# Attention and expert kernel on eight cores: two projections and two evictions lead each quad, and xn is made and transposed later

### What does this kernel compute?

```python
def attention(x, cond):                     # 16 query heads, 8 key heads, 128 wide, twice: self and cross
    ln = LN(x)
    q  = LN_head(fp8(ln / q_in)  @ wq);   k  = LN_head(fp8(ln / k_in) @ wk);  v = fp8(ln / v_in) @ wv
    qx = LN_head(fp8(ln / qx_in) @ wqx);  kx, vx = split(cond @ w_kv_x);      kx = LN_head(kx)
    cat = concat(gqa(q, k, v), gqa(qx, kx, vx))
    return fp8(cat / smooth) @ wproj * scale

def experts(x):                             # 8 experts of 176, the best two per token, and a shared one of 352
    w = top2(softmax(x @ gate_w.T))
    return sum_e w[e] * (silu(x @ w1[e]) * (x @ w3[e]) @ w2[e]) + shared(x)

x = x + attention(layernorm(x), cond)
x = x + experts(layernorm(x))
```

### What does the change do?

TensorE now projects blocks 0 and 1 before it transposes block 0 of the quad before, and project 2 stands between transposes 0 and 1. ScalarE evicts raw 0 and raw 1 first, then transposed block 0, then raw 2, then transposed blocks 1 and 2. For quads (0, 1) and (0, 2), ScalarE evicts raw 0 and raw 1 at the end of the step before, ahead of its own share of that step's normalising. In step (t, 3), VectorE makes `xn` after the statistics of blocks 0 and 1 and no longer ahead of them, TensorE transposes it after the scores and no longer ahead of the transposed probabilities, and ScalarE evicts it after the transposed probabilities.

```diff
@@ -67,6 +67,9 @@
 TANH_AT_LAST = UP_AT_LAST
 GATE_AT_LAST = {(0, "early"): (0,), (0, "mid"): (1, 2), (0, "late"): (3,), (1, "early"): (4,), (1, "mid"): (5,), (1, "late"): (6,)}
 DOWN_AT_LAST = {(1, "early"): (0, 1), (1, "mid"): (2,), (1, "late"): (3,), (2, "late"): (4,), (3, "end"): (5, 6)}
+
+
+EVICTED_AHEAD = ((0, 1), (0, 2))
 
 DEPTH = 4
 
@@ -553,11 +556,23 @@
                                    bias=vec[:, ln + 1:ln + 2]).then_inc(qkT_ready, 1)
 
 
+                def evict(tn, jn, blk):
+                    tf, jf = back(tn, jn, 2)
+                    act.wait_ge(proj_done, by(16, tn, 4 * jn + blk + 1))
+                    act.wait_ge(qk_transposed, by(12, tf, 3 * jf + blk + 1))
+                    act.activation(raw[:, jn % 2, 4 * blk:4 * blk + 4, :].rearrange("p a b -> p (a b)"),
+                                   bank[P_BANK[blk % 2]][:, :], ACT.Copy).then_inc(raw_ready, 1)
+
                 def evac_raw(blk):
-                    act.wait_ge(proj_done, by(16, t, 4 * j + blk + 1))
-                    act.wait_ge(qk_transposed, by(12, t2, 3 * j2 + blk + 1))
-                    act.activation(raw[:, b, 4 * blk:4 * blk + 4, :].rearrange("p a b -> p (a b)"),
-                                   bank[P_BANK[blk % 2]][:, :], ACT.Copy).then_inc(raw_ready, 1)
+                    if not ((t, j) in EVICTED_AHEAD and blk < 2):
+                        evict(t, j, blk)
+
+
+                def evict_ahead():
+                    tn, jn = back(t, j, -1)
+                    if (tn, jn) in EVICTED_AHEAD:
+                        for blk in range(2):
+                            evict(tn, jn, blk)
 
 
                 def evac_values():
@@ -613,14 +628,14 @@
 
                 if has(t, j):
                     evac_raw(0)
+                if has(t, j):
+                    evac_raw(1)
                 if has(t1, j1):
                     evac_T(0)
                 if has(t, j):
-                    evac_raw(1)
+                    evac_raw(2)
                 if has(t1, j1):
                     evac_T(1)
-                if has(t, j):
-                    evac_raw(2)
                 if (t, j) == (0, 0):
                     first_halves(5, first_others, (TV, TX))
                 if has(t1, j1):
@@ -629,17 +644,17 @@
                     spread_out(1)
                 tanh("early")
 
+
+                if has(t2, j2):
+                    act.wait_ge(p_transposed, by(4, t2, j2 + 1))
+                    t3, j3 = back(t, j, 3)
+                    act.wait_ge(pv_done, by(4, t3, j3 + 1))
+                    act.activation(pT[:, :, :].rearrange("p g n -> p (g n)"), bank[T_BANK[1]][:, :], ACT.Copy).then_inc(pT_ready, 1)
                 if ffn(t - 1) and j == 3:
                     act.wait_ge(xn_transposed, by(1, t - 1, 1))
                     act.wait_ge(up_done, by(NU, t - 3, NU))
                     act.activation(xnT[:, (t - 1) % 2, :, :].rearrange("p c n -> p (c n)"), bank[T_BANK[0]][:, 0:H],
                                    ACT.Copy).then_inc(xnT_ready, 1)
-
-                if has(t2, j2):
-                    act.wait_ge(p_transposed, by(4, t2, j2 + 1))
-                    t3, j3 = back(t, j, 3)
-                    act.wait_ge(pv_done, by(4, t3, j3 + 1))
-                    act.activation(pT[:, :, :].rearrange("p g n -> p (g n)"), bank[T_BANK[1]][:, :], ACT.Copy).then_inc(pT_ready, 1)
 
                 if (t, j) == (-1, 2):
                     act.wait_ge(z_transposed, 1)
@@ -707,6 +722,7 @@
                     spread_out(3)
                 if j > 0:
                     scale_cat(1)
+                evict_ahead()
                 if has(t, j):
 
                     act.wait_ge(rstd_step, by(44, t, 11 * j + 11))
@@ -1040,10 +1056,6 @@
                 rank_before()
                 binade()
 
-                if routing:
-                    dve.wait_ge(ln2_pow, by(2, f, 2))
-                    dve.wait_ge(xn_transposed, by(1, f - 1, 1))
-                    dve.tensor_scalar(xn[:, :], x1[:, :], f_mv[:, 0:1], f_r[:, :], ALU.subtract, ALU.mult).then_inc(ln2_step, 1)
                 rank_ahead()
                 magic()
                 rank_sum()
@@ -1054,6 +1066,10 @@
                 head_stats(1)
                 if j > 0:
                     pull()
+                if routing:
+                    dve.wait_ge(ln2_pow, by(2, f, 2))
+                    dve.wait_ge(xn_transposed, by(1, f - 1, 1))
+                    dve.tensor_scalar(xn[:, :], x1[:, :], f_mv[:, 0:1], f_r[:, :], ALU.subtract, ALU.mult).then_inc(ln2_step, 1)
                 head_stats(2)
                 if (t, j) == (0, 0):
                     first_values()
@@ -1358,22 +1374,17 @@
                     project(0)
                 if (t, j) == (0, 0):
                     keep_busy(6)
+                if has(t, j):
+                    project(1)
                 if has(t1, j1):
                     transpose_qk(0)
                 if has(t, j):
-                    project(1)
+                    project(2)
                 if has(t1, j1):
                     transpose_qk(1)
-                if has(t, j):
-                    project(2)
                 if has(t1, j1):
                     transpose_qk(2)
                 feed("early")
-                if ffn(t - 1) and j == 3:
-                    pe.wait_ge(ln2_step, by(3, t - 1, 3))
-                    pe.wait_ge(combs_ready, by(NB, t - 2, NB))
-                    pe.wait_ge(qkT_ready, by(12, t1, 3 * j1 + 3))
-                    transposes(T_BANK[0], lambda i: xn[:, i * P:i * P + P], 2).then_inc(xn_transposed, 1)
                 if has(t2, j2):
                     pe.wait_ge(p_ready, by(4, t2, j2 + 1))
                     pe.wait_ge(qkT_ready, by(12, t1, 3 * j1 + 2))
@@ -1390,6 +1401,11 @@
                                                         qkT[:, 4 + 2 * g + bt, 64 * h:64 * h + 64],
                                                         qkT[:, g, 64 * bt:64 * bt + 64], start=True, stop=True)
                     last.then_inc(scores_done, 1)
+                if ffn(t - 1) and j == 3:
+                    pe.wait_ge(ln2_step, by(3, t - 1, 3))
+                    pe.wait_ge(combs_ready, by(NB, t - 2, NB))
+                    pe.wait_ge(qkT_ready, by(12, t1, 3 * j1 + 3))
+                    transposes(T_BANK[0], lambda i: xn[:, i * P:i * P + P], 2).then_inc(xn_transposed, 1)
                 if has(t + 1) and j == 2:
                     pe.wait_ge(ln1_step, by(3, t + 1, 3))
                     pe.wait_ge(qkT_ready, by(12, t1, 3 * j1 + 3))
```

### What does the profiler show before the change?

The page is one execution under the profiler, slowest core; times in us unless marked ns, Lnnn a source line. Parts: engine busy times, 40 slices in busy tenths (PEclk is TensorE's granted clock), DMA queues, the critical chain, the costliest instruction groups (busy, mean ns, idle before and its releaser), DMA issues.

```text
span 280.9 us, 6356 instructions; the slowest of 8 cores (278.3 to 280.9 us)
## 1 busy us (share of the span) xinstructions
PE 249.0 (89%) x2107; PEld 185.6 (66%) x2107; DVE 222.5 (79%) x721; ACT 174.5 (62%) x418; POOL 162.0 (58%) x333
## 2 busy tenths in 40 slices
PE   2856788798888789999999989999999979999996
PEld 2634454465545456867777757779776759998995
DVE  6874589979989899998887999997848697676431
ACT  2547679577597958693856776867619586511320
POOL 6556986759495755865847194919485552232131
PEclk9999999979999999999999999999999999999999
DMA  5999999994000200000000001000000000000000
GB/s 72 172 172 238 240 266 229 208 274 124 2 0 1 60 1 2 0 2 1 4 0 2 19 0 41 0 4 4 1 2 19 0 21 2 1 2 1 19 2 19
DMA packets 6896, 15.63 MB, mean 56 GB/s; under 512 B 1424, under 2 KB 3568, under 8 KB 6736
## 3 DMA queue, kind: packets, MB, share of 16 engines
q0 software_dynamic: 2304, 5.24, 12.5%
q1 hardware_dynamic: 4560, 9.99, 11.9%
HBM read 19.60 MB, written 0.52 MB: 72 GB/s over the span
## 4 chain that ended last, share of the span: by engine, by line
PE 51%; DVE 23%; POOL 8%; ACT 7%; issue 6%; DMA 4%; POOLq 0%; ACTq 0%; DVEq 0%
PE bank L1304 16%; PE bank L1316 8%; DVE stats L849 6%; PE bank L1257 6%; PE bank L1266 6%; PE bank L1224 4%; PE bank L1389 3%; PE bank L1278 3%; DMA w_attn<-in_w_blocks 3%; PE bank L1437 3%; ACT raw L714 2%; DVE raw L859 2%; ACT raw L559 2%; POOL rstd L492 2%; DVE xp L795 2%
## 5 line engine op out<-in xcount | busy, mean ns | idle before, releaser
L1266 PE MATMUL bank<-w_attn,xp 128*128 128x512 f16 x192 | 50.3, 385 | 8.2 <-DVE xp L795 4.8
L1304 PE MATMUL bank<-xnT,w_up 128*128 128x128 f32 x448 | 55.2, 277 | 0.1
L1304 PEld LDWEIGHTS bank<-xnT,w_up 128*128 128x128 f32 x448 | 52.3, 192 | 1.7 <-DVE gu L892 0.6
L456 POOL TENSOR_TENSOR act_ff<-gu,combs 128x256 f32<-128x256 f32 x28 | 21.3, 768 | 48.8 <-DVE gu L892 36.6
L849 DVE BATCH_NORM_STATS2 stats<-raw 128x6 f32<-128x128 f32 x192 | 41.2, 277 | 8.2 <-ACT raw L559 8.2
L598 ACT ACTIVATE cat<-bank,inv_smooth 128x128 bf16<-128x128 f32 x128 | 35.7, 384 | 5.3 <-PE bank L1278 5.3
L1224 PEld LDWEIGHTS bank<-ident,raw 128*128 128x128 f32 x192 | 22.7, 144 | 24.1 <-DVE raw L859 8.8
L551 ACT ACTIVATE qkT<-bank,vec,ln_scale 128x512 f32<-128x512 f32 x48 | 38.1, 794 | 0.4 <-PE bank L1224 0.2
L1224 PE MATMUL bank<-ident,raw 128*128 128x128 f32 x192 | 30.7, 284 | 7.0 <-ACT raw L714 3.9
L498 POOL TENSOR_SCALAR raw<-raw,rstd,shift 128x128 f32<-128x128 f32 x64 | 32.2, 515 | 1.7
L559 ACT ACTIVATE raw<-bank 128x512 f32<-128x512 f32 x48 | 29.2, 608 | 5.5 <-PE bank L1266 2.9
(11 more groups left out here) (137 smaller groups left out, 461.9 us busy)
## 6 DMA issues: line engine op xcount, KB each, us to landing
w_attn<-in_w_blocks POOLq DMA_DIRECT2D x12, 256.0 KB, 12.2
w_kv<-in_kv_blocks SPq DMA_DIRECT2D x4, 512.0 KB, 10.4
w_proj<-in_proj_blocks POOLq DMA_DIRECT2D x4, 512.0 KB, 15.9
w_up<-in_w1T SPq DMA_DIRECT2D x1, 1760.0 KB, 10.8
w_up<-in_w3T SPq DMA_DIRECT2D x1, 1760.0 KB, 22.3
w_down<-in_w SPq DMA_DIRECT2D x1, 1664.0 KB, 32.1
xin<-in_x SPq DMA_DIRECT2D x4, 128.0 KB, 5.7
cin<-in_cond SPq DMA_DIRECT2D x4, 128.0 KB, 4.8
```

The costliest lines, as they stand in the source:

```text
L1266: last = nc.tensor.matmul(dst, xp[:, ty, part, c, :], w_attn[:, i, c, :], start=(c == 0 and part == 0), stop=(c == KC - 1 and part == 1))
L1304: last = nc.tensor.matmul(dst, w_up[:, w, c, at:at + P], xnT[:, fu % 2, c, :], start=(c == 0), stop=(c == KC - 1))
```

### How long did it take before?

| | before |
|---|---|
| median of 3 runs | 283.02 us (282.07 to 307.9) |
| profiled execution, its own time | 282.58 us |
| its span, slowest core (all eight: 278.3 to 280.9) | 280.9 us |
| TensorE matmul busy | 249.0 us (89%) |
| VectorE busy | 222.5 us (79%) |
| ScalarE busy | 174.5 us (62%) |
| GpSimd busy | 162.0 us (58%) |
| chain of waits, by engine | PE 51%, DVE 23%, POOL 8%, ACT 7%, issue 6%, DMA 4% |

### Faster or slower?

About level: a run takes 0.35% more time than it did.

The changed kernel takes 283.41 us (median of 20 runs) and the kernel before 282.69 us (20 runs beside them): ratio 1.0035, 95% interval 1.002 to 1.005. It is slower by a third of a per cent. (Where the cores of one die ran at a lower clock for much of an execution, that execution is left out of every ratio and count here, but not of the two medians.) The profiled execution took 284.03 us, with a span of 282.3 us on its slowest core.

The account below looks back on a forecast made before the run. VectorE was taken to set the pace in the first tiles and TensorE once the expert part is fed in. Gains of 2.3 and 0.5 less 0.8 us made 2.0 us of 283.0: 281.0 us, between 278.0 and 283.6.

Parts of the forecast that it names:

- the forecast's 0.8 us of new waits: Loss term: xn is made two blocks of statistics later and TensorE may reach its transposes first; perhaps 0.8 us comes back.
- VectorE sets the pace in the first part and its waits for evicted projections are what counts; 2.3 us come back.: First tiles: of VectorE's 8.2 us in nine waits, a quarter to a third comes back through earlier evictions, 2.3 us.
- TensorE's 6.8 us of waits for normalised heads can nearly all be covered by the projection that now stands ahead.: First tiles: a 1.03 us projection ahead of both transposes covers nearly all these waits, but alone is not worth 6.8 us.
- In the second part, where TensorE is full, the change finds little.: Once the expert part is fed in, TensorE is busy 20.00 of 20 us, leaving little idle time to fill.
- Making xn later gives 0.5 us.: Hides part of VectorE's 2.4 us of waits for xn's factor, only where VectorE has the lead: 0.5 us.
- The hole of 1.60 us ahead of xn mostly moves to the scores.: On TensorE the transposed probabilities slip into the hole, but the scores need the same last eviction; counted as nothing.
- The strongest way to the other side: late xn and late normalising.: xn about 1 us late in four tiles, normalising behind two evictions delaying transposes: 286 us; over 2% slower, chance 0.03.

### Why was the prediction wrong?

The forecast was 281.0 us, 2.0 us faster. Measured were 283.41 us, and 0.35% slower than before (0.2 to 0.5%). The time lies inside the range, near its upper end, and that is luck: the direction was wrong. A gain did come, but of the two losses that ate it the sum had one at nothing and the other far too small.

Up to the start of the expert part, 103 us, the change won 1.5 us on a core that keeps its clock (86.4 to 84.9 us, counted from project 3 of step (0, 0) at 17 us to project 0 of step (2, 0)), and two losses took more than that back on the slowest core. The first, which nothing in the forecast stood for, is the granted clock of TensorE: the change makes cores with two 3.4 us stretches of half clock common, 34 of 152 against 12 of 264 before, and near 25 us, in the profiles, 14 of 32 cores of the kernels with the new order and open holes against none of 32 of the others. Such cores take 281.4 us (median), those with one 279.9 and those with none 278.7, and the metric is the slowest of eight. With small idle matmuls in TensorE's two holes near 25 us no core of 96 had two, and the kernel took 281.82 us, ratio 0.9978 to before. The second, of which the forecast's 0.8 us of new waits took in only those for xn, is waits of TensorE's projections for evictions: with the old order of the head from 54 us on, the kernel took 281.77 us, ratio 0.9969. Take away either, and the change makes the kernel faster; with both it is slower.

- *VectorE sets the pace in the first part and its waits for evicted projections are what counts; 2.3 us come back.* The place was right and the size high: 1.5 us up to the expert part. Without the two pairs of evictions ahead it was 0.6 us (85.9 us), so they made 0.9 us of it. The 8.2 us came from a core whose clock had fallen at 56.6 us; on one that kept it the same wait was 6.3 us, and it fell to 3.5 us. Of these 2.8 us VectorE gave back 1.9 us, as it then waited longer for the scores (1.5 us of that ahead of 104 us). Its waits for both, core 1 before and core 5 after:

```profile
DVE stats L849 <- ACT raw L559: 6.3, 7, 2.9
...
DVE smax L1080 <- PE bank L1389: 4.1, 5, 1.1
```

```profile
DVE smax L1096 <- PE bank L1400: 6.0, 6, 1.7
...
DVE stats L865 <- ACT raw L563: 3.5, 2, 2.0
```

- *TensorE's 6.8 us of waits for normalised heads can nearly all be covered by the projection that now stands ahead.* This step failed. On an undisturbed core they fell from 6.7 to 2.9 us, but waits of projections for evictions rose from 0.6 to 5.8 us: project 1 for the eviction of the values (1.7 us, 0.6 of it there before) and project 2 for that of raw 0 (4.1 us). Nor were the 6.7 us all in the first part: 2.1 us of them, in four places, lie behind 103 us. I counted what a moved projection hides and left out what it waits for. Two PSUM banks for four blocks mean that each projection needs an eviction, and ScalarE's list was no shorter.
- *In the second part, where TensorE is full, the change finds little.* It lost 0.85 us there (174.95 to 175.8 us), by the same new waits: 0.24 and 0.53 us in step (2, 1), where one of 0.42 us had been. With the old head order from 54 us on this part was back at 174.9 us.
- *Making xn later gives 0.5 us.* Alone it cost 0.5 us by the traces, and moved the time by nothing that can be measured (0.9994, 0.9977 to 1.0012). VectorE's wait for its factor shrank from 2.4 to 1.1 us (three waits of 0.44 us went, of which only the first is ahead of the expert part, and the last, 1.06 us at 250 us, stayed), but TensorE waited 1.14 us for xn instead (0.96 us in the whole change). That wait was in the sum, at 0.8 us for all new waits together.
- *The hole of 1.60 us ahead of xn mostly moves to the scores.* That it would not close was right, the place was not: with the xn part alone it became 0.39 us ahead of the transposed probabilities, 0.48 us ahead of the scores and 1.14 us ahead of xn, where TensorE now waits for VectorE.
- *The strongest way to the other side: late xn and late normalising.* Wrong mechanism: late xn alone left the time where it was (0.9994), and the evictions put ahead of the normalising won 0.9 us on a core that keeps its clock. The clock was in neither the sum nor the rivals, though the page before had it: one digit 7 in the row of granted clock, and cores 0 and 4, the slowest of eight, at 0.994.

Why does the clock fall? Before, TensorE waited 1.17, 0.91 and 1.50 us in step (0, 1), more than the 0.19, 0.91 and 1.09 us after. But before, a projection stood between each two of these waits. In the changed order all projections of the head come first, and from 22.5 us to the scores at 25.9 us TensorE has eight transposes and two holes. Here are the 3.4 us of this step in which TensorE is least busy, on cores that kept their clock: before (core 1), changed (core 5), changed without the evictions ahead (core 5), and, at the changed kernel's place, changed with fillers (core 0). Behind the comma stands the busy time of TensorE, then of its weight loads, VectorE, ScalarE and GpSimd, then the granted clock, the DMA share and GB/s.

```profile
19.30:22.70 3.40, 1.52 (x8) 0.78 (x8) 1.09 (x4) 1.64 (x5) 3.21 (x6) 1.00 1.07 255
```

```profile
22.50:25.90 3.40, 1.32 (x10) 0.88 (x10) 1.24 (x6) 3.31 (x7) 2.57 (x9) 1.00 1.06 260
```

```profile
20.90:24.30 3.40, 1.15 (x8) 0.56 (x7) 0.76 (x4) 2.92 (x7) 3.01 (x9) 1.00 1.03 236
```

```profile
22.10:25.50 3.40, 3.40 (x32) 3.31 (x32) 1.23 (x6) 3.30 (x7) 2.57 (x10) 1.00 1.06 243
```

The busy time goes 1.52, 1.32, 1.15 and 3.40 us, and the profiles have 0, 4, 5 and 0 of eight cores that fall near 25 us. And core 2 of the changed kernel while its clock is at half:

```profile
25.60:29.00 3.40, 3.40 (x29) 2.00 (x24) 1.55 (x3) 0.83 (x2) 3.24 (x6) 0.51 1.09 235
```

The change lowered TensorE's waits in this step in sum and made its thinnest stretch thinner. That filling it removes the falls there is shown. The busy time alone does not explain a fall: near 103 us the thinnest 3.4 us are 1.53 to 1.55 us busy in every kernel here, the one before too, and the clock fell there on 1 of 8 cores before, 2 of 8 with the change and 4 of 8 with the fillers. Nor is it shown why some cores fall and others with the same timeline do not: cores 5 and 7 kept their clock with the same waits. No run here tells what sets them apart. The Trainium skill, "TensorE: Matmul & The Clock Gate", section "A second HAM failure mode: psum-queue depth-cycling", tells of a kernel whose frequent short pauses between groups of matmuls, as banks are cycled, are enough to swing the clock between its two levels. This trace agrees in that no long pause was needed: the pauses ahead of the falls near 25 us were 0.91 us and 1.1 us long, and the granted clock behind them was 0.51.

A third loss is real on some cores and does not set the time, the late input: the change brings VectorE to the input of tile 2 1.3 us earlier, and on some cores it is not there yet. With it queued ahead of the expert weights the cores without a stretch of half clock took 277.95 us, against 278.75 us in the kernel before. The kernel's time did not move with it (ratio 1.004), as the slowest core was one with two stretches in 7 of 8 executions.

### What carries over to other kernels?

When an order is changed to fill an engine's waits, list for every moved instruction what it waits for itself, above all the eviction of the PSUM bank that it writes, and not only what it covers. On several cores with a gated clock, look at the spread of the cores first: the slowest core can be the one whose clock fell (here in 15 of 19 executions it had two stretches), so how the idle time is spread on TensorE can count for more than its sum. A handful of idle matmuls in a hole is a cheap test of that (here 13 of them, 0.4 us spent and 1.6 us of 283.4 gained).

### What did the runs show of the hardware that was not expected?

- A stretch of half clock lasts 3.4 us, or 6.8 us where the thin stretch ahead of it is longer (the changed kernel without evictions ahead, four of eight cores). Near 25 us it begins in or within 1.3 us behind a wait of TensorE of 0.9 to 2.2 us, none of them long.
- With the two holes near 25 us filled, none of eight profiled cores had a stretch of half clock there, but four still had one near 103 us.
- Its cost hangs on what it slows: 1.3 us near 25 us, 1.7 us at the start of the expert part in the new order, and 1.0 us there in the old one (1.35 us in the kernel before).
- The cores of one chip run one program with the same waits to 0.1 us where no DMA is waited for, and still some fall and some don't. The share of cores with two stretches went from 5% (12 of 264) to 22% (34 of 152) by an order of instructions, and to none (0 of 96) by 13 small matmuls.
